# Reordering a two-group whitening chain: group 0 runs through to its matrices before the last tile of group 1

## What was changed

The order lists of three engines change. On VectorE pivots 6 and 7 of chain 0 and all that follows up to `amat 0 1` run ahead of mask 3 and group 1's chain. On TensorE `root 0` stands between pieces 10 and 11, and `shift 0` and jobs 0 and 1 ahead of group 1's sums (`stat 1`); jobs 2 to 15 lie around and behind chain 1's joins, and all of them ahead of `root 1`. On ScalarE `shift 0` and `fin 0 1` stand ahead of `root 1`, and `z 2 3` behind `fin 6`. Where the results of `mu` and `mupp` lie in PSUM changes as well, with the waits that belong to it.

```diff
--- before.py
+++ after.py
@@ -105,23 +105,23 @@
     first 0 devmu 0 rec 0 first 1 quot 0 second 0 heron 0 second 1 rate 0 rated 0 spread 0 1 devrate 0 mu 0 mm 0
     init 0 less 0
     pivot 0.0 update 0.0 pivot 0.1 update 0.1 pivot 0.2 update 0.2 mask 2 ap 2 comp 2 pivot 0.3 update 0.3
-    pivot 0.4 update 0.4 pivot 0.5 update 0.5 mask 3 ap 3 comp 3 ds 1 dq 1 pivot 0.6 update 0.6
-    pivot 0.7 sums 1 update 0.7 square 1 rows 0 var 1 dev 1 devrow 1 first 2 devmu 1 rec 1 first 3 quot 1
-    pick 0 second 2 heron 1 sum 0 second 3 rate 1 base 0 rated 1 spread 2 3 amat 0 1 devrate 1 mu 1 mm 1
-    init 1 less 1
+    pivot 0.4 update 0.4 pivot 0.5 update 0.5 pivot 0.6 update 0.6 pivot 0.7 update 0.7 rows 0 pick 0 sum 0 base 0
+    amat 0 1 mask 3 ap 3 comp 3 ds 1 dq 1
+    sums 1 square 1 var 1 dev 1 devrow 1 first 2 devmu 1 rec 1 first 3 quot 1 second 2 heron 1 second 3 rate 1
+    rated 1 spread 2 3 devrate 1 mu 1 mm 1 init 1 less 1
     pivot 1.0 update 1.0 pivot 1.1 update 1.1 pivot 1.2 update 1.2 pivot 1.3 update 1.3 pivot 1.4 update 1.4
     pivot 1.5 update 1.5 pivot 1.6 update 1.6 pivot 1.7 update 1.7 rows 1 pick 1 sum 1 base 1 amat 2 3
     fin 17 19 21 23 25 27 29 31
 """)
 ACT_ORDER = steps("""
-    root 0 z 0 1 root 1 shift 0
-    fin 0 1 z 2 3 fin 2 3 4 5 6 7 8 9 10 11 12 13 14 15 shift 1 fin 16 18 20 22 24 26 28 30
+    root 0 z 0 1 shift 0
+    fin 0 1 root 1 fin 2 3 4 5 6 z 2 3 fin 7 8 9 10 11 12 13 14 15 shift 1 fin 16 18 20 22 24 26 28 30
 """)
 PE_ORDER = steps("""
     fill 12 piece 0 spare 0 fill 1 piece 1 fill 1 piece 2 fill 1 piece 3 fill 1 piece 4 fill 1 spare 1 piece 5
-    spare 2 spare 3 fill 3 stat 0 piece 6 7 mu 0 cov 0 piece 8 mupp 0 piece 9 10 11
-    stat 1 root 0 mu 1 shift 0 cov 1 job 0 1 2 mupp 1 job 3 4 5 6 7 8 9 10 11 root 1 job 12 13 14 shift 1
-    job 15 16 17 18 19 20 21 22 23 24 25 26 27 28 29 30 31
+    spare 2 spare 3 fill 3 stat 0 piece 6 7 mu 0 cov 0 piece 8 mupp 0 piece 9 10 root 0 piece 11
+    shift 0 job 0 1 stat 1 job 2 3 4 mu 1 cov 1 job 5 mupp 1 job 6 7 8 9 10 11 12 13 14 15 root 1 shift 1
+    job 16 17 18 19 20 21 22 23 24 25 26 27 28 29 30 31
 """)
 
 NUMBER = {}
@@ -259,7 +259,7 @@
         s_sums, s_flat, s_root, s_shift = ([ps_solve[:, g, lo:hi] for g in range(GROUPS)]
                                            for lo, hi in ((0, 48), (64, 128), (128, 192), (192, 200)))
 
-        s_mu, s_mupp = ([ps_solve[:, 1, lo:hi], ps_ring[:, JOB_BANKS - 1, lo:hi]] for lo, hi in ((256, 264), (264, 265)))
+        s_mu, s_mupp = ([ps_solve[:, 1 - g, lo:hi] for g in range(GROUPS)] for lo, hi in ((256, 264), (264, 265)))
 
         piece_landed = [sem(f"piece_landed_{i}") for i in range(len(PIECES))]
         rows_landed = [sem(f"rows_landed_{i}") for i in range(len(ROW_LOADS))]
@@ -702,6 +702,8 @@
 
             def join_mu(g):
                 pe.wait_ge(chain[g], AFTER["rate"])
+                if g == 1:
+                    pe.wait_ge(shift_made, 1)
                 product(s_mu[g], rate_column(2 * g), dev_mu[:, g, 0], True, False)
                 product(s_mu[g], rate_column(2 * g + 1), dev_mu[:, g, 1], False, True).then_inc(mu_joined, 1)
 
@@ -747,8 +749,6 @@
                             pe.wait_ge(rows_landed[i], 16)
                 if e < NT:
                     pe.wait_ge(chain[e // 2], AFTER["comp_" + ab(e)])
-                if e == JOB_BANKS - 1:
-                    pe.wait_ge(mupp_copied, GROUPS)
                 if e >= JOB_BANKS:
                     wait_made(pe, finished, "fin", e - JOB_BANKS)
                 rows = slice(s.quad * QUAD, (s.quad + 1) * QUAD)
```

## The program it belongs to

```python
x = x + zca(group_norm(x, 32 groups), weight, bias)    # x: 32 x 128 x 56 x 56, f32
def zca(x):                       # 16 groups of 8 channels, over all 32 samples and pixels
    xc  = x - mean
    cov = einsum('gim,gjm->gij', xc, xc) / M + 1e-4 * eye
    e, v = eigh(cov)
    proj = einsum('gik,gk,gjk->gij', v, rsqrt(e), v)
    return einsum('gij,gjm->gim', proj, xc) * weight + bias
```

## Baseline

| | |
|---|---|
| time, median of 3 runs | 69.68 us (69.37 to 70.2) |
| the profiled execution's own time, and its span | 68.46 us, 66.9 us (the slowest core; all cores 64.5 to 66.9) |
| busy PE, DVE, ACT | 73%, 40%, 26% of the span |
| bytes | HBM read 13.13 MB, written 6.42 MB |
| DMA share and granted TensorE clock, 24 to 30 us | 0.98, 0.80 |
| 30 to 36 us | 0.98, 0.63 |
| 40 to 44 us | 0.99, 0.50 |
| 44 to 48 us | 0.70, 0.50 |
| 48 to 52 us | 1.03, 0.50 |
| 52 to 56 us | 0.71, 0.50 |
| 56 to 60 us | 1.01, 0.71 |
| 60 to 67 us | 0.71, with no matmul |

### One profiled run, no edit

The page is one execution under the profiler, slowest core; times in us unless marked ns, Lnnn a source line. Parts: engine busy times, 40 slices in busy tenths (PEclk is TensorE's granted clock), DMA queues, the critical chain, the costliest instruction groups (busy, mean ns, idle before and its releaser), DMA issues.

```text
span 66.9 us, 2078 instructions; the slowest of 8 cores (64.5 to 66.9 us)
## 1 busy us (share of the span) xinstructions
PE 49.1 (73%) x732; PEld 32.5 (48%) x732; DVE 26.7 (40%) x145; ACT 17.7 (26%) x40; POOL 2.3 (3%) x13
## 2 busy tenths in 40 slices
PE   0999864579988884699934269999999999960000
PEld 0332742558747873699924168363352747510000
DVE  1000000030042967883057983787815046691000
ACT  2600000000000100061000101389993795780000
POOL 4000008000000000000000000000000000000000
PEclk9999999999999999755579855555555555599555
DMA  0599799999999999999999999997699579999960
GB/s 0 103 272 182 215 281 331 303 323 311 316 303 338 323 313 291 345 342 326 347 304 356 262 292 337 334 380 271 253 400 379 208 289 373 395 375 342 384 241 22
DMA packets 5626, 19.69 MB, mean 294 GB/s; under 512 B 752, under 2 KB 1136, under 8 KB 5616
## 3 DMA queue, kind: packets, MB, share of 16 engines
q1 hardware_dynamic: 5616, 19.56, 87.3%
HBM read 13.13 MB, written 6.42 MB: 292 GB/s over the span
## 4 chain that ended last, share of the span: by engine, by line
PE 52%; DMA 15%; DVE 10%; issue 7%; SPq 4%; DVEq 0%
PE ps_ring L666 44%; DMA t_buf<-xt 15%; PE ps_solve L666 8%; SPq L323 2%; DVE out_buf L553 2%; SPq L334 2%; DVE second L439 1%; DVE masked L382 1%; SPq L332 1%; DVE rate L458 1%; DVE rec L446 1%; DVE moving L402 1%; DVE moving L395 1%; DVE v L417 0%; DVE m_sq L413 0%
## 5 line engine op out<-in xcount | busy, mean ns | idle before, releaser
L666 PE MATMUL ps_ring<-t_buf 128*64 128x65 f32 (+1 forms) x400 | 17.0, 247 | 4.5 <-DMA t_buf<-xt 2.8
L666 PEld LDWEIGHTS ps_ring<-t_buf 128*64 128x64 f32 (+1 forms) x400 | 15.3, 159 | 7.2 <-issue 6.9
L666 PE MATMUL ps_ring<-x_buf,a_mat 32*32 32x392 f32 x256 | 16.9, 819 | 0.0
L651 ACT ACTIVATE out_buf<-ps_ring,fin_add 128x392 f32<-128x392 f32 x24 | 12.6, 597 | 4.9 <-PE ps_ring L666 4.7
L666 PEld LDWEIGHTS ps_ring<-x_buf,a_mat 32*32 32x32 f32 x256 | 7.4, 134 | 5.1 <-issue 4.2
L666 PE MATMUL ps_ring<-filler 128*128 128x512 f16 x20 | 8.0, 533 | 1.6 <-DVE filler L377 1.6
L382 DVE TENSOR_TENSOR masked<-ps_ring,cst 128x64 f32<-128x64 f32 x4 | 0.9, 224 | 20.7 <-PE ps_ring L666 20.7
L628 ACT ACTIVATE root<-v 128x6 f32<-128x6 f32 x2 | 0.4, 210 | 26.3 <-DVE dev L421 26.3
L553 DVE TENSOR_SCALAR out_buf<-ps_ring,fin_add 128x392 f32<-128x392 f32 x8 | 4.8, 624 | 4.2 <-ACT fin_add L644 2.8
L666 PEld LDWEIGHTS ps_ring<-filler 128*128 128x128 f16 x20 | 2.3, 125 | 4.8 <-issue 4.3
L517 DVE SCALAR_TENSOR_TENSOR gj<-outer,rinv,gj 128x56 f32<-128x56 f32 x16 | 4.4, 277 | 0.4
(11 more groups left out here) (59 smaller groups left out, 31.1 us busy)
## 6 DMA issues: line engine op xcount, KB each, us to landing
x_buf<-x SPq DMA_DIRECT2D x8, 784.0 KB, 24.1
out<-out_buf SPq DMA_DIRECT2D x15, 392.0 KB, 3.7
t_buf<-xt SPq DMA_DIRECT2D x11, 520.0 KB, 12.7
t_buf<-xt SPq DMA_DIRECT2D x1, 650.0 KB, 5.9
out<-out_buf SPq DMA_DIRECT2D x2, 196.0 KB, 4.2
cst<-const SPq DMA_DIRECT2D x1, 171.5 KB, 7.8
wb<-scale_bias SPq DMA_DIRECT2D x1, 9.0 KB, 8.5
```

Source lines behind the costliest of these rows:

```text
L651: act.activation(dst, src, ACT.Identity, bias=bias).then_inc(finished["act"], 1)
L666: return pe.matmul(out_, lhsT, rhs, start=start, stop=stop, skip_group_check=True)
```

## Timing with the edit

New time over old: 1.0542, so slower.

The changed kernel takes 73.28 us (median of 4 runs, 72.27 to 73.77) against 69.78 us (69.37 to 70.2) for the kernel before: a ratio of 1.0542, 95% interval 1.0394 to 1.0689. It is slower by 3.5 us. The profiled execution took 72.27 us, with a span of 70.7 us on the slowest core (core 5; all cores 69.0 to 70.7 us, before 64.5 to 66.9 us).

The account below looks back on a forecast made before the run. Full transfers bound the kernel until about 44 us, then stores waiting on whatever lets outputs finish. Group 1's first finishes 1.5 to 2 us earlier were to move the end about 1.4 us, to 68.3 us, range 67.0 to 69.8.

Parts of the forecast that it names:

- the price of a late mask 3: VectorE and TensorE: piece 11 and mask 3 come about 1.2 us later than 34.20 us.
- The win-back: Chain 1, no longer sharing VectorE with chain 0's end, regains half or more; matrices at 51.5 to 52.2 us against 51.51.
- its 3.2 MB of stores: Group 0's first stores, waiting when the loads end, fill the transfer hole at 44 us; alone this moves the end little.
- the dip to 0.70: Transfers at 44 to 48 us before the change: share 0.70, about 1.2 us lost.
- Group 1's bias: ScalarE, through with group 0 earlier: bias about 1 us after chain 1's base rows, near 52.3 us instead of 54.34.
- The prediction's opposite end: Stall ahead of piece 11 and jobs ahead of group 1's sums delay chain 1 over 2.5 us, clock 0.50: 70.6 us.

## Afterwards

### Why the prediction was wrong

The prediction was 68.3 us, a gain; measured were 73.28 us, a loss of 3.5 us.

**The main cause.** The chain of group 1 sets the end, and the change postpones it: its matrices came at a median over the cores of 54.97 us instead of 49.88 us, 5.1 us later in the two profiled executions. Two links of this chain now stand behind work of group 0. Mask 3 (VectorE's first step on the sums of group 1's last tile) waits until VectorE has ended group 0's chain, which is 3.0 us of the 5.1 us. The root product of group 1 stands behind jobs 12 to 15 on TensorE, which is 1.6 us. The other 0.5 us lie between mask 3 and the inverse.

With VectorE's new order alone the kernel took 72.89 us against 70.73 us (ratio 1.0346, interval 1.0175 to 1.0516); with that order and the early root product of group 0, 73.75 us against 70.51 us. With the late root product of group 1 alone it took 71.4 us against 70.51 us, within the spread. With VectorE's order and group 0's root product as before, but all sixteen jobs of group 0 ahead of group 1's root product and group 1's scaled means late on ScalarE, it took 72.76 us against 70.51 us, and the ranges do not touch. So each half alone costs about 2.2 us and both 3.5 us: in the two profiled executions VectorE's order is the larger part of the delay, but it is not the only one, and the two do not add up.

One rival is not VectorE's order itself but what it does to group 0: in the two runs with that order and the old list of TensorE, group 0's first job also came late, at medians of 43.34 and 43.67 us instead of 39.60 us. The traces speak against it. In each of the seven profiled executions the cores ended at a median of 14.7 to 16.5 us after group 1's matrices, whether group 0's first job came at 35.99 us, as in the changed kernel, or at 43.67 us. With VectorE's order alone that job was 7.7 us later than in the changed kernel, group 1's matrices 1.0 us earlier, and the median span 70.0 us against 69.7 us.

**The step that failed: the price of a late mask 3.** The prediction put it at 1.2 us, which it took from the slowest core, where VectorE had idled 3.46 us ahead of mask 3 and TensorE was still summing. That was right for that core: there mask 3 went from 34.20 to 35.18 us. But it had run its last pieces at a granted clock of 0.63. On core 4, at 0.96, VectorE waited only 0.32 us, and on three cores not at all; on core 4 mask 3 went from 31.17 to 34.98 us. Before, mask 3 came 11.5 to 14.9 us after the second tile's mask by core; after, 15.4 to 16.5 us on every core. The cores that had been fast became as slow as the others. The price, as a median over the cores, was 3.0 us in these two executions and 1.2 to 3.6 us over all pairs of executions with the old and the new order.

**The step left out.** Nothing was priced for group 1's root product behind jobs 12 to 15. The inverse lay ready for 2.13 us (0.55 us before). TensorE's list runs in order, so each job ahead of a product of the critical chain is paid by the chain. Up to 0.8 us of it is an idle TensorE: the last three jobs waited for a finish on ScalarE, which had to make group 1's scaled means first; with the root product late alone, no core waited so. This step failed on the slowest core of before as well: its matrices were forecast at 51.5 to 52.2 us and came at 54.37 us instead of 51.51 us, with 1.0 us from mask 3, 0.3 us from there to the inverse and 1.6 us from the root product.

**The win-back that failed.** Chain 1 was to win back half or more once it had VectorE for itself. From the sums of group 1 to its inverse the median did fall from 12.31 to 11.76 us; but from mask 3 to those sums it rose from 2.16 to 3.12 us. Part of that is the product for them standing behind jobs 0 and 1 on TensorE: on the two cores with a granted clock of 1.00 at 36 to 38 us it took 2.58 and 2.60 us, on the other six 3.03 to 3.82 us. The rest goes with the clock: with VectorE's order and group 0's early root product but no job ahead, it took 2.15 us on the one core at 1.00 there and 2.77 to 2.87 us on the seven at 0.50 to 0.73. The net is a loss of 0.4 us.

**The stores that were not there.** Group 0's first job came at 35.99 us (predicted 35.7 us), as reckoned. But its 3.2 MB of stores were to be waiting when the loads end, and were not: by 48 us every core had sent three of group 0's eight pairs of outputs to be stored, where the kernel before had sent three to six. Job 5 and those behind it wait for joins of the late chain 1. The share of the transfers at 44 to 48 us has a median over the cores of 0.90 against 0.87; the dip to 0.70 was that of a slow core (0.87 on it now). Then the transfers of the slowest core fell to 0.24 at 48 to 52 us, for want of group 0's own outputs, and to 0.39 at 56 to 60 us, for want of group 1's.

**What came true by luck.** Group 1's bias came 0.21 us after its matrices instead of 2.47 us. The prediction put this down to ScalarE being through with group 0 earlier. It came with the late root product: with that product alone moved behind job 15 the gap was 0.21 us, and in the changed kernel with it moved back, 2.46 us. The gain sat on matrices that were 5.1 us late. The prediction's opposite end, a chain 1 delayed by over 2.5 us, is what happened, at twice its size and with 73.28 us instead of 70.6 us, but only in part by the ways it named: VectorE's order holds mask 3 without a stall ahead of piece 11, and the jobs ahead of group 1's sums cost about 0.4 us at the full clock.

The old order interleaved the two chains on VectorE, and taking the interleaving out cost 2.2 us (72.89 against 70.73 us).

### What to carry to other kernels

When two serial chains share engines and the second one sets the end, work of the first may stand ahead of the second's only where the second is waiting anyway; starting the first chain's outputs early buys nothing if they only fill the time until the second's are due, or wait themselves behind joins of the second. Read the idle time you mean to use on every core, not only on the slowest: a core at a lower clock can show holes that the others do not have. In an engine's ordered list, price each item that moves ahead of a link of the critical chain, also far behind the place of the change.

### What the hardware showed

The clock of TensorE made most of the spread of mask 3 before (31.17 us on core 4, 34.20 us on core 0): pieces 9 to 11 took 3.02 us on core 4, where the granted clock was 0.96 at 30 to 36 us, and 5.47 us on core 0, where it was 0.63. In the changed kernel core 5 did two pieces in 2.09 us at a granted clock of 1.00 (28 to 32 us), idled 2.83 us for the inverse, and then needed 2.00 us for one; a clock of 0.50 was granted from there to 60 us. The product for group 1's sums paid for it too, as told above. The Trainium skill, TensorE: Matmul & The Clock Gate, section What's actually happening, gives two states of 1.2 and 2.4 GHz; these rows agree, with about 1.05 and 2.00 us for a piece.
